# First stage of a hybrid block on eight cores: inverse roots by logarithm and exponential, and a new order of loads, projections, fillers and decays

**Profile.** How to read it: one execution, slowest core, us unless ns; L and a number is a source line. 1 busy time by engine, 2 the same in 40 slices (tenths; PEclk the granted TensorE clock), 3 DMA queues, 4 the chain that set the end, 5 groups by cost and what they waited for, 6 DMA issues and landing times.

```text
span 115.8 us, 2148 instructions; the slowest of 8 cores (114.5 to 115.8 us)
## 1 busy us (share of the span) xinstructions
PE 102.6 (89%) x834; PEld 85.8 (74%) x834; DVE 78.5 (68%) x182; ACT 55.5 (48%) x121; POOL 50.8 (44%) x46
## 2 busy tenths in 40 slices
PE   0934999999979999899999999996787999999990
PEld 0302986996425766499999999996776969799990
DVE  0299364769999888995476854589999656744211
ACT  5035699999942453555223143259903535223200
POOL 7008910980946996445990302406686700000000
PEclk9996569999999999999999999999999999999999
DMA  4999999970000100000000200000000000000011
GB/s 88 225 257 304 311 277 290 340 263 24 3 0 0 54 36 6 0 0 6 0 0 0 45 0 6 0 0 0 0 6 3 0 0 6 0 0 0 0 45 45
DMA packets 2761, 7.64 MB, mean 66 GB/s; under 512 B 448, under 2 KB 1088, under 8 KB 2496
## 3 DMA queue, kind: packets, MB, share of 16 engines
q1 hardware_dynamic: 2608, 7.45, 21.4%
q10 hardware_dynamic: 144, 0.07, 0.2%
HBM read 7.12 MB, written 0.26 MB: 64 GB/s over the span
## 4 chain that ended last, share of the span: by engine, by line
PE 66%; DVE 24%; DMA 4%; issue 3%; ACT 1%; DVEq 0%
PE bank L1052 9%; PE bank L1054 9%; PE bank L1053 9%; PE bank L1208 4%; DMA xin<-x 4%; DVE attending L275 3%; PE bank L1092 3%; PE bank L1163 3%; PE bank L1392 3%; DVE v_pad L302 3%; PE bank L1067 3%; DVE xn L710 2%; PE bank L1223 2%; PE bank L1087 2%; PE bank L1279 2%
## 5 line engine op out<-in xcount | busy, mean ns | idle before, releaser
L1052 PE MATMUL bank<-dn_hi,h_hi 128*128 128x256 f32 x40 | 11.5, 288 | 1.8 <-DVE h_lows L342 1.8
L1208 PE MATMUL bank<-q_heads,kT 128*128 128x512 f32 x24 | 12.1, 605 | 0.7 <-DVE attending L275 0.7
L342 DVE SCALAR_TENSOR_TENSOR h_lows<-bank,h_hi 128x512 fp32r<-128x512 f32 x10 | 6.8, 688 | 6.7 <-ACT h_hi L611 6.7
L1053 PE MATMUL bank<-dn_hi,h_lows 128*128 128x256 f32 x40 | 11.3, 282 | 0.0
L1054 PE MATMUL bank<-dn_lo,h_hi 128*128 128x256 f32 x40 | 11.3, 281 | 0.0
L611 ACT ACTIVATE h_hi<-bank 128x512 fp32r<-128x512 f32 x10 | 6.0, 599 | 10.9 <-PE bank L1054 9.1
L1052 PE MATMUL bank<-xT_hi,up_hi 128*128 128x256 f32 (+1 forms) x36 | 10.1, 281 | 0.0
L1053 PE MATMUL bank<-xT_hi,up_lo 128*128 128x256 f32 (+1 forms) x36 | 10.0, 279 | 0.0
L1054 PE MATMUL bank<-xT_lo,up_hi 128*128 128x256 f32 (+1 forms) x36 | 10.0, 279 | 0.0
L1052 PEld LDWEIGHTS bank<-dn_hi,h_hi 128*128 128x128 f32 x40 | 7.5, 189 | 2.0 <-DVE h_lows L342 2.0
L408 POOL TENSOR_TENSOR decay<-decay,cst 128x1024 f32<-128x1024 f32 x2 | 4.8, 2392 | 8.6 <-ACT decay L544 8.6
(11 more groups left out here) (204 smaller groups left out, 311.7 us busy)
## 6 DMA issues: line engine op xcount, KB each, us to landing
up_f<-up_q SPq DMA_DIRECT2D x1, 1024.0 KB, 13.1
dn_f<-dn_q SPq DMA_DIRECT2D x1, 1024.0 KB, 17.2
wb_f<-wb SPq DMA_DIRECT2D x1, 896.0 KB, 13.4
wb_f<-wqkv SPq DMA_DIRECT2D x2, 384.0 KB, 6.7
attending<-lora SPq DMA_DIRECT2D x1, 768.0 KB, 10.2
row<-rows SPq DMA_DIRECT2D x1, 576.0 KB, 13.8
xin<-x SPq DMA_DIRECT2D x2, 256.0 KB, 4.3
cst<-table SPq DMA_DIRECT2D x1, 372.5 KB, 8.4
```

The source lines that it names most:

```text
L342: dve.scalar_tensor_tensor(out=dst, in0=ps, scalar=0.0, in1=low(h_hi[:, ms, cols_]), op0=ALU.max, op1=ALU.subtract).then_inc(s[f"h_lo{k}"], 1)
L1052: pe.matmul(ps, a_hi, b_hi, start=start, stop=False)
L1053: pe.matmul(ps, a_lo, b_hi, start=False, stop=False)
L1208: pe.matmul(S[i % 2][:, :], slot_keys(kT[:, g, :], sl), q_heads[:, g, h0:h0 + nh, QSLICE[sl]], start=True, stop=True).then_inc(s["scores_r ...
```

**Old kernel.**

| what | before |
|---|---|
| device time, median of 3 runs | 118.17 us (117.94 to 119.23) |
| time of the profiled execution | 118.01 us |
| its span, slowest core (6) | 115.8 us (all cores 114.5 to 115.8) |
| PE / DVE / ACT / POOL busy | 102.6 / 78.5 / 55.5 / 50.8 us |
| DVE busy, 21.0 to 25.5 / 25.5 to 30.0 / 30.0 to 40.0 us | 3.86 / 3.73 / 9.81 us |
| granted TensorE clock, 8.7 to 11.4 / 11.4 to 14.0 / 14.0 to 17.0 us | 0.67 / 0.50 / 0.59 |
| ACT `rs_t` L507, square roots | x6, mean 296 ns |
| DVE `rs_y` L704, reciprocal in the chain at 45.70 us | 0.18 us |

**Reference program.**

```python
def _layernorm(x, axis=-1, eps=1e-05):
    m = jnp.mean(x, axis=axis, keepdims=True)
    v = jnp.var(x, axis=axis, keepdims=True)
    return (x - m) / jnp.sqrt(v + eps)
...
# lightning attention (attn_a): B 4, N 512, C 256, 16 heads of 16, decays exp(-slope * distance)
qkv = (x @ Wqkv + bqkv).reshape(B, N, 3, H, hd)
q, k, v = (qkv[0], qkv[1], qkv[2])
attn = lightning_attn(q, k, v, slopes)
out = attn.transpose(0, 2, 1, 3).reshape(B, N, C)
return out @ Wout + bout
...
# feature map (attn_b), before its projection and its sines and cosines
n = jnp.sqrt(jnp.sum(x * x, axis=-1, keepdims=True))
x = x / jnp.maximum(n, 1e-06)
...
# ffn: weights dequantised from 4 bits, with a low-rank part
return (q.astype(jnp.float32) - 7.5) * jnp.repeat(scale, BLOCK, axis=1)
y1 = x1 @ w_up + b_up + x1 @ w_up_lora_a @ w_up_lora_b
...
x = x + _L0_attn_a_ref(_layernorm(x, axis=-1), ...)
x = x + _L0_ffn_ref(_layernorm(x, axis=-1), ...)
x = x + _L0_attn_b_ref(_layernorm(x, axis=-1), ...)
x = x + _L0_ffn_ref(_layernorm(x, axis=-1), ...)
```

**Patch.** The square root and the reciprocal become a logarithm and an exponential of minus one half of it, both on ScalarE, in one table set that is loaded by hand. The causal, position and block tables are loaded after the packed up weights, and `cols` before the second half of `wqkv`. GpSimd makes the low parts of k's weights only when all four tiles are normalised, then those of q, and those of v behind `lora_lo`; the selection table `sel_r` moves from GpSimd to VectorE. TensorE runs k's projection by high parts first, then both halves of q, part 0, v's projection, part 1 and the transposes of k, with two fillers more near the start. ScalarE computes three of the eight first decays before it copies the lora table, and the other five behind k's copies.

```diff
-C_IDENT, C_DELTA, C_CAUSAL, C_POS, C_BLOCK = 0, P, 2 * P, 3 * P, 4 * P
+C_IDENT, C_CAUSAL, C_POS, C_BLOCK, C_DELTA = 0, P, 2 * P, 3 * P, 4 * P
...
             sp.dma_start(qkv_f[:, 0, :], wqkv[:, 0, :]).then_inc(s["qkv_in0"], 16)
+            sp.dma_start(vec[:], cols).then_inc(s["vec_in"], 16)
             sp.dma_start(qkv_f[:, 1, :], wqkv[:, 1, :]).then_inc(s["qkv_in1"], 16)
             sp.dma_start(cst[:, C_DELTA:C_ALL], table[:, C_DELTA:C_ALL]).then_inc(s["table_in"], 16)
             sp.dma_start(lora_f, lora).then_inc(s["lora_in"], 16)
-            sp.dma_start(vec[:], cols).then_inc(s["vec_in"], 16)
             sp.dma_start(up_f[:].bitcast(I32), up_q).then_inc(s["up_in"], 16)
+            sp.dma_start(cst[:, C_CAUSAL:C_DELTA], table[:, C_CAUSAL:C_DELTA]).then_inc(s["masks_in"], 16)
...
+            pool.wait_ge(s["xn0"], SLOTS)
             qkv_low(0, D, 2 * D)
+            qkv_low(1, D, 2 * D)
             qkv_low(0, 0, D)
-            qkv_low(1, D, 2 * D)
             qkv_low(1, 0, D)
+            pool.wait_ge(s["lora_lo"], 2)
             for kt in range(KT):
                 qkv_low(kt, 2 * D, 3 * D)
-            pool.wait_ge(s["table_in"], 16)
-            pool.tensor_scalar(sel_r[:], cst[:, C_SEL:C_ALL].unsqueeze(2).broadcast_to([P, 2 * SEL_TILES + ONES, QB]), 1.0, 0.0,
-                               ALU.mult, ALU.add).then_inc(s["sel_r"], 1)
-
-            pool.wait_ge(s["sel_r"], 1)
...
+            pool.wait_ge(s["masks_in"], 16)
             causal(0)
...
-                act.activation(rs_t[:, t0:t1], mv[:, t0:t1, 1], ACT.Sqrt, bias=eps[:]).then_inc(s["sd_ready"], 1)
-
-            def load_table(nth, function):
-
-                act.activation(table_test[:, nth:nth + 1], eps[:], function)
-
-            act.dma_start(cst[:, C_IDENT:C_DELTA], table[:, C_IDENT:C_DELTA]).then_inc(s["ident_in"], 16)
+                act.activation(rs_t[:, t0:t1], mv[:, t0:t1, 1], ACT.Ln, bias=eps[:]).then_inc(s["var_log"], 1)
+                act.wait_ge(s["var_log"], nth + 1)
+                act.activation(rs_y[:, t0:t1], rs_t[:, t0:t1], ACT.Exp, scale=-0.5).then_inc(s["sd_ready"], 1)
+
+            def load_table(name):
+
+                act.preload_act_table_set(name)
+
+            act.dma_start(cst[:, C_IDENT:C_CAUSAL], table[:, C_IDENT:C_CAUSAL]).then_inc(s["ident_in"], 16)
             act.wait_ge(s["eps_set"], 1)
-            load_table(0, ACT.Sqrt)
+            load_table("natural_log_exp_and_others")
 
             deviations(0, 0, 2)
             deviations(1, 2, SLOTS)
             act.wait_ge(s["qkv_in0"], 16)
             act.activation(qkv_hi[:, 0, :], qkv_f[:, 0, :], ACT.Copy).then_inc(s["qkv_hi"], 1)
-            act.wait_ge(s["qkv_in1"], 16)
-            act.activation(qkv_hi[:, 1, :], qkv_f[:, 1, :], ACT.Copy).then_inc(s["qkv_hi"], 1)
-
             for half in range(2):
                 act.wait_ge(s["tr0"], half + 1)
                 act.activation(xT_hi[:, :, half * 2 * P:(half + 1) * 2 * P], features(T[half]), ACT.Copy).then_inc(s["hi0"], 1)
-
-            act.wait_ge(s["lora_in"], 16)
-            act.activation(lora_r, lora_f, ACT.Copy).then_inc(s["lora_hi"], 1)
-
-            load_table(1, ACT.Exp)
+                if half == 0:
+                    act.wait_ge(s["qkv_in1"], 16)
+                    act.activation(qkv_hi[:, 1, :], qkv_f[:, 1, :], ACT.Copy).then_inc(s["qkv_hi"], 1)
+
             act.wait_ge(s["vec_in"], 16)
             act.mul(nslope[:], vec[:, V_SLOPE:V_SLOPE + H], -1.0).then_inc(s["slopes_neg"], 1)
             act.mul(nslope_col[:], vec[:, V_SLOPE_COL:V_SLOPE_COL + KT], -1.0).then_inc(s["slopes_neg"], 1)
+            act.wait_ge(s["table_in"], 16)
+            act.activation(k_decay[:], vec[:, V_SLOPE:V_SLOPE + H], ACT.Exp, scale=cst[:, C_AGE:C_AGE + 1])
+            act.activation(blk_decay[:], vec[:, V_SLOPE_COL:V_SLOPE_COL + KT], ACT.Exp, scale=-float(P)).then_inc(s["exps_small"], 1)
+            act.wait_ge(s["slopes_neg"], 2)
+
+            def decays(h0, h1):
+                for h in range(h0, h1):
+                    ins = act.activation(decay[:, h, :], cst[:, C_DELTA:C_DELTA + P], ACT.Exp, scale=nslope[:, h:h + 1])
+                return ins
+
+            decays(0, 3)
+            act.wait_ge(s["lora_in"], 16)
+            act.activation(lora_r, lora_f, ACT.Copy).then_inc(s["lora_hi"], 1)
 
             for m in range(KT):
                 act.wait_ge(s["k_proj"], m + 1)
                 act.activation(kT[:, m, :], M[m][:, :], ACT.Identity, bias=vec[:, V_BQK + KT + m:V_BQK + KT + m + 1]).then_inc(s["kT_ready"], 1)
...
-            decays(0)
+            decays(3, HG).then_inc(s["exps"], 1)
...
-            load_table(2, ACT.Sqrt)
             deviations(2, 0, 2)
...
-            act.activation(rs_y[:, 0:48], rs_t[:, 0:48], ACT.Sqrt).then_inc(s["norm_root"], 1)
-            load_table(3, ACT.Sin)
+            act.activation(rs_y[:, 0:48], rs_t[:, 0:48], ACT.Ln).then_inc(s["norm_log"], 1)
+            act.wait_ge(s["norm_log"], 1)
+            act.activation(rs_y[:, 0:48], rs_y[:, 0:48], ACT.Exp, scale=-0.5).then_inc(s["norm_root"], 1)
+            load_table("trig_and_small")
...
             squared_sines(3)
+            load_table("natural_log_exp_and_others")
...
                 dve.wait_ge(s["sd_ready"], nth + 1)
-                ln.done(dve.reciprocal(rs_y[:, cols_], rs_t[:, cols_]))
                 newton(cols_)
...
             for half in range(2):
                 split_lo("0", half + 1, slice(half * 2 * P, (half + 1) * 2 * P), features(T[half]))
 
-
+            dve.wait_ge(s["table_in"], 16)
+            dve.tensor_scalar(sel_r[:], cst[:, C_SEL:C_ALL].unsqueeze(2).broadcast_to([P, 2 * SEL_TILES + ONES, QB]), 1.0, 0.0,
+                              ALU.mult, ALU.add).then_inc(s["sel_r"], 1)
...
             keep_busy(O[0], WARM_START, v_pad[:, 0].rearrange("p h c -> p (h c)"))
+            keep_busy(O[0], 1, v_pad[:, 0, 0:HG].rearrange("p h c -> p (h c)"))
             pe.wait_ge(s["ident_in"], 16)
             transposes("0", T[0], (0, 1), 0)
+            keep_busy(O[0], 1)
             transposes("0", T[1], (2, 3), 0)
...
                 pe.wait_ge(s["hi0"], half + 1)
                 cols_ = slice(half * 2 * P, (half + 1) * 2 * P)
-                for w in (qkv_hi, qkv_lo):
-                    if half == 0 and w is qkv_lo:
-                        pe.wait_ge(s["qkv_lo"], 3)
+                for kt in range(KT):
+                    pe.wait_ge(s["qkv_hi"], kt + 1)
                     for m in range(KT):
-                        for kt in range(KT):
-                            pe.matmul(M[m][:, cols_], w[:, kt, (KT + m) * P:(KT + m + 1) * P], xT_hi[:, kt, cols_],
-                                      start=half == 0 and kt == 0 and w is qkv_hi, stop=False)
+                        pe.matmul(M[m][:, cols_], qkv_hi[:, kt, (KT + m) * P:(KT + m + 1) * P], xT_hi[:, kt, cols_], start=half == 0 and kt == 0, stop=False)
+            for kt in range(KT):
+                pe.wait_ge(s["qkv_lo"], kt + 1)
+                for m in range(KT):
+                    pe.matmul(M[m][:, :], qkv_lo[:, kt, (KT + m) * P:(KT + m + 1) * P], xT_hi[:, kt, :], start=False, stop=False)
             pe.wait_ge(s["lo0"], 2)
             for m in range(KT):
                 feat_by_low(M[m][:, :], qkv_hi, (KT + m) * P, slice(0, N)).then_inc(s["k_proj"], 1)
-            pe.wait_ge(s["qkv_lo"], 4)
-            feat(O[0][:, :], qkv_hi, qkv_lo, 0, slice(0, N)).then_inc(s["q_proj"], 1)
+            for m in range(KT):
+                for w, t in ((qkv_hi, xT_hi), (qkv_hi, xT_lo), (qkv_lo, xT_hi)):
+                    if w is qkv_lo:
+                        pe.wait_ge(s["qkv_lo"], 4)
+                    for kt in range(KT):
+                        ins = pe.matmul(O[m][:, :], w[:, kt, m * P:(m + 1) * P], t[:, kt, :], start=kt == 0 and t is xT_hi and w is qkv_hi,
+                                        stop=w is qkv_lo and kt == KT - 1)
+                ins.then_inc(s["q_proj"], 1)
             part(0)
-            feat(O[1][:, :], qkv_hi, qkv_lo, P, slice(0, N)).then_inc(s["q_proj"], 1)
+            pe.wait_ge(s["qkv_lo"], 6)
+            for pair in range(2):
+                for j in range(2):
+                    ins = tok(T[pair][:, j * D:(j + 1) * D], xT_hi, xT_lo, tile(2 * pair + j), qkv_hi, qkv_lo, 2 * D, 3 * D)
+                ins.then_inc(s["v_proj"], 1)
             part(1)
             for pair in range(2):
...
-            pe.wait_ge(s["qkv_lo"], 6)
-            for pair in range(2):
-                for j in range(2):
-                    ins = tok(T[pair][:, j * D:(j + 1) * D], xT_hi, xT_lo, tile(2 * pair + j), qkv_hi, qkv_lo, 2 * D, 3 * D)
-                ins.then_inc(s["v_proj"], 1)
             for sl in range(SLOTS):
```

More of the change, by code:

```diff
@@ L228, in hybrid_block @@
         spread = [prod[0], diff.rearrange("p t n -> p (t n)")]
-        table_test = sb("table_test", [P, 4])
         v_bias = sb("v_bias", [P, P])
@@ L233, in hybrid_block @@
         s = {}
```

(16 more changed lines are left out.)

**Forecast.** The first stage's end was taken as bound by a TensorE and VectorE chain to the last v_pad. 118.17 + 0.4 (queue) + 0.3 (roots) gave 118.9, set at 118.7 us for surviving early win; range 116.8 to 119.9.

**Outcome.** Run time went up by 1.1%.

| | before | after |
|---|---|---|
| device time, median of 4 runs | 118.28 us | 119.66 us (119.51 to 119.88) |
| ratio, 95% interval | | 1.0109 (1.0068 to 1.015) |
| time of the profiled execution, span of its slowest core | 118.01, 115.8 us (core 6) | 119.88, 118.1 us (core 3; all cores 115.2 to 118.1) |
| PE / DVE / ACT / POOL busy | 102.6 / 78.5 / 55.5 / 50.8 us | 104.2 / 76.6 / 53.6 / 49.8 us |
| table loads of ScalarE | 5 | 3 |

The account below looks back on a forecast made before the run.

Parts of the forecast that it names:

- the early part: Start of the first stage: second pair of normalisations takes half of 1.52 us without GpSimd, tiles ready about 1.4 us earlier.
- a later wait: First stage: lora table's low terms stay near 16.7 us, then GpSimd makes v's low parts, to 18.15 us.
- the early gain: Tiles ready about 1.4 us earlier and earlier projections; what these won was to turn into VectorE's queue.
- the 0.4 us of VectorE's queue: Behind v's projection, part 1, k_dec and v_pad end at 25.85 us, where v_pad ended at 25.48: 0.4 us lost.
- the roots: Later roots: second activation of about 0.3 us for a 0.18 us reciprocal; two or three on the chain, 0.3 us together.

**Why the forecast had the way right and the size too small.**

The forecast was 118.7 us, 0.4% above the 118.17 us known then. Measured were 119.66 us against 118.28 us, a ratio of 1.0109 (1.0068 to 1.015). The time lies inside the range of 116.8 to 119.9 us, but the growth is more than twice the forecast one.

**The main cause: v's projection was put ahead of part 1 and of k's transposes on TensorE.** VectorE's part 1, `k_dec` and `v_pad` then all queue behind it, TensorE waits 2.21 us for them, and in five of the eight cores profiled its clock falls to half behind that wait. With only this order put back the changed kernel took 117.86 us, a ratio to the kernel before of 0.992 (0.9875 to 0.9964). The rest of the change thus gains 0.8%, and this one order costs 1.9%: about 1.0% by the clock (TensorE kept busy in the wait took the time to a ratio of 1.0007) and the other 0.9%, which is the difference, by the longer queue. Added up, -0.8 + 0.9 + 1.0 is the 1.1% measured, where each ratio has an interval of some 0.4% to either side. No run splits the 0.8% among the other parts of the change.

**Right: the early part gets faster.** The forecast took half of 1.52 us for the second pair of normalisations once GpSimd keeps still. It was 0.74 us, and the tiles were ready near 9.5 us instead of 11.3.

**Right: a later wait ends last, and the early gain turns into VectorE's queue.** The forecast worked out v's low parts to 18.15 us and the last `v_pad` at 25.85 us. The length of this stretch was right: with the lora table's low terms at 16.7 us, 25.85 - 16.7 is 9.15 us from them to the last `v_pad`, and it took 9.1 us in all eight cores. The last `v_pad` ended at 25.2 to 26.5 us, the latest in the slowest core. The four `v_pad` took 1.40 us where 1.5 was assumed, the four `k_dec` 1.41 as assumed, and the lora table was 0.75 us later in the slowest core than the row of before had it (13.98 against 13.23 us). With v's low parts no longer held behind the lora table the kernel took 119.31 us, a ratio of 1.0044 (1.0003 to 1.0085): some 0.6% of the time lies in that wait, as far as intervals that overlap can say.

**Mis-sized: the 0.4 us of VectorE's queue, by what it was compared with.** The forecast set 25.85 us against the 25.48 us of the kernel before in its slowest core. That core was the latest of the eight: in the others the last `v_pad` ended at 23.9 to 24.8 us. Counted from the table's low terms it came 8.78 us later in the slowest core and 7.5 to 8.4 us later in the others. In the slowest core the chain from 12 us on ran through TensorE's projections, and the granted clock was 0.50 from 11.4 to 14 us and 0.59 to 17 us; the changed kernel has 1.00 there in every core. So the new order makes the queue 0.3 us longer in that one core and 0.7 to 1.6 us in the others.

**Left out: what a wait of TensorE costs afterwards.** The step "25.85 us, where v_pad ended at 25.48: that is 0.4 us lost" let part 2 follow the last `v_pad` as before. In the three cores that kept their clock it did, 0.65 to 0.66 us behind it. In the slowest core the granted clock was 0.50 for 2.1 us from 25.7 us on, and 0.71 in the 2 us behind; the first eight products of k with v took 2.05 us instead of 1.13, and part 2's work on VectorE began 1.74 us behind the last `v_pad`. In the five cores in which the clock fell, the rest of the span from the last `v_pad` on was 91.6 us, in the three others 90.0: that is 1.6 us. Nine fillers of 2.17 us together, put into the wait, did not shorten VectorE's queue, kept the clock at 1.00 behind the wait and the rest of the span at 90.0 us in all eight cores, and took the time to 118.39 us, a ratio of 1.0007 (0.9967 to 1.0047). So the clock is worth 1.0% of the time, a term that the forecast's sum did not have. The forecast could have seen the wait, though not in which cores the clock would fall: its own times left TensorE without work from the end of k's transposes, near 22 us, to the first `v_pad`, near 24.7. The Trainium skill ("TensorE: Matmul & The Clock Gate", Part 1) says of the array's clock that "the default state is throttled, and activity releases the throttle"; this trace agrees in the five cores in which the granted clock fell behind the wait (0.50 to 0.58 from 26 to 28 us) and not in the three that kept 1.00.

**Mis-sized the other way: the roots.** The forecast gave 0.3 us for two or three roots on the chain, from an activation of about 0.3 us in place of a reciprocal of 0.18. At the layer norm near 45 us the second activation took 0.20 us, and the distance from the first activation to the Newton step grew from 0.53 to 0.56 us. With the roots alone changed the kernel took 118.63 us, a ratio of 0.9992 (0.9949 to 1.0035). That kernel also has three loads of a table set instead of five, 1.28 us each, and no time shows for them. The square root's load before the last layer norm, for one, ran at 95.5 us in the kernel before, ahead of its variances at 97.75. Without the 0.3 us the forecast would have been 118.4 us; they covered part of what was left out, and that the forecast came as near as it did is to that extent luck. The Trainium skill ("ScalarE: Activation LUTs", "Table sets: the hidden batching unit") names a set that holds both exponential and logarithm; the loads fell from five to three, which agrees.

What stays open: no run took the fillers and the freed low parts together. With v's low parts freed, the queue from the table's low terms to the last `v_pad` was 8.1 us in most cores, 1.0 us shorter, but TensorE's wait of 2.2 us stayed, and in the slowest core the granted clock behind it was 0.55; what the two remedies give together in the changed order is not known.

**What to carry to other kernels.**

When work is reordered on the engine that feeds, follow the consumer's queue in its own order: the operand that moved forward helps nobody while the consumer must first do work that moved behind it. Then look for every new wait of TensorE in the planned schedule, and charge the matmuls behind it at the lower clock as a possible cost; if the wait can't be filled with work, fillers may do: nine of them, 2.17 us in a wait of 2.21 us, did not lengthen the queue here. Compare a planned instant with all cores of the kernel before and not with its slowest alone. A change with a good half and a bad half is best timed with one part undone: here the good half was worth 0.8% and hidden under a loss of 1.9%.

**What the runs showed of the hardware that was not expected.**

The same wait of 2.21 us was followed by a lower granted clock in five cores (0.50 to 0.58 from 26 to 28 us) and by 1.00 in three, in one execution of one program; the five lost 1.6 us by it. So the cost of a wait differs by core, and the time of the kernel, which is that of the slowest core, tends to include it. The stretch at the lower clock also moved with the order of the work: the kernel before had it between 8.7 and 17 us in five cores, the changed kernel there in none. GpSimd's subtractions beside VectorE's normalisations from SBUF went with 0.78 us more for two (1.52 us in the kernel before, 0.74 us in the changed one, where GpSimd starts behind them). `k_dec`, which reads PSUM, took 1.41 us in both kernels, with GpSimd busy with other products beside part of it.
